# Batch norm folded into transposed weights, one order table per engine laid out anew, and every unit's layer 2 as a high and a low part

## The edit

- The weights of layers 1 and 2 come transposed from the host, so a unit's scale and shift are per-partition scalars: ScalarE scales each 128x128 block, TensorE transposes it back into PSUM, ScalarE copies the high part and VectorE subtracts for the low one. The trip of the batch-norm rows through DRAM, the three 0.5 MB spread loads and five full-width GpSimd passes are gone.
- All small inputs come in one table of one DMA.
- WHOLE is 0: no layer 2 is a float32 product; all 64 are in high and low part.
- The loop of rounds is gone: PLAN holds every engine's order to the end, in finer steps (halves of scores, key rows, values, transposes); the 32 stored products of layer 3 are spread nearly to the end.
- Loads: w2 ahead of chunk 4, each batch's own x behind its third chunk (x_own of batch 3 ahead of chunk 15), the output weights as soon as the last projections are done.

```diff
-WHOLE = UPB // 2
+WHOLE = 0
-    "fold": (8, 10, 12),
-    "low_weights": (13, 14, 25),
-    "pick": (0, 1, 2, 3, 5, 6, 7, 9, 15, 16, 17, 18, 20, 21, 22, 23),
-    "xn_first": (11, 19, 24, 26),
+    "params": (0,),
+    "pick": (1, 2, 3, 4, 6, 7, 8, 10, 11, 12, 13, 14, 15, 17, 18, 19),
+    "params_w1": (5,),
+    "xn_first": (9, 16, 20, 22),
+    "low_wo": (21,),
...
                 load_chunk(0)
-                sp.dma_start(consts[:], consts_in).then_inc(consts_loaded, 16)
+                sp.dma_start(table[:], table_in).then_inc(table_loaded, 16)
                 load_chunk(1)
...
                 sp.dma_start(wqk[:], wqk_in)...
+                sp.dma_start(w_T[W1][:], w_T_ins[W1]).then_inc(w_T_loaded[W1], 16)
+                load_chan(0)
                 load_own(0)
+                sp.dma_start(w_T[W2][:], w_T_ins[W2]).then_inc(w_T_loaded[W2], 16)
                 for k in range(RING, NCH):
                     load_chunk(k)
-                    if k == 5:
-                        sp.wait_ge(prm_ready, 1)
-                        sp.dma_start(bn_rows[0:2]..., prm[:, 5]).then_inc(bn_stored, 16)
-                        sp.dma_start(bn_rows[2]..., prm[0:E, 7]).then_inc(bn_stored, 16)
-                    if k == 6:
-                        sp.wait_ge(bn_stored, 32)
-                        for i, row in enumerate((0, 2, 1)):
-                            sp.dma_start(bn_bc[:, i]..., bn_rows[row]...to_broadcast([P, E * P])).then_inc(bn_bc_loaded[i], 16)
+                    if k % CPB == 2:
+                        load_chan(k // CPB)
+                        load_own(k // CPB)
...
-                def fold_weights(step):
-                    pool.tensor_tensor(w_raw[n][:], w_raw[n][:], bn_bc[:, step], op).then_inc(bn_bc_used, 1)
-                def low_weights(n):
-                    pool.tensor_tensor(w_lo[n][:], raw[:], w_hi[n][:].bitcast(F32), ALU.subtract)...
+                    if s == "weights_T":                                     # TensorE
+                        pe.wait_ge(w_scaled, HALVES * b + half + 1)
+                        for i in range(E // 2):
+                            mm = pe.transpose(weights_bank(b, half)[:, i * P:(i + 1) * P], w_T[b][:, half * E // 2 + i], ident)
+                        mm.then_inc(weights_T_full, 1)
+                    if s == "scale_weights":                                 # ScalarE
+                        act.wait_ge(prm_ready, 1)
+                        act.wait_ge(w_T_loaded[b], 16)
+                        for e in range(half * E // 2, (half + 1) * E // 2):
+                            op = act.activation(w_T[b][:, e], w_T[b][:, e], ACT.Identity, scale=scale_all[...], bias=add)
+                    if s == "low_weights":                                   # VectorE
+                        dve.tensor_tensor(w_lo[b][:, es]..., weights_bank(b, half), w_hi[b][:, es]..., ALU.subtract)...
...
-                for i in range(ROUNDS + 2):                                  # TensorE
-                    if i < ROUNDS:
-                        layer2(STORE + i)
-                    if i + 1 < ROUNDS:
-                        layer1(STORE + i + 1)
-                    if i == 0:
-                        first_of_layer3()
-                    for a in range(stored_by(i - 1), stored_by(i)):
-                        layer3_stored(a)
-                    if 1 <= i <= ROUNDS:
-                        layer3(STORE + i - 1)
+                    if s == "layer3_stored":
+                        layer3_stored(b)
+                    if s == "layer3":
+                        layer3(b)
```

More of the change, by code:

```diff
@@ new lines @@
+ADDED = tuple((b, j) for b in (0, 2, 1, 3) for j in range(HALVES))
+FIRST_OVER = STORE - (10 if WHOLE else 8)
+TABLE = {"ident": P, "column_of": HD, "centre": P, "prm": 5 * 2 * E, "bq": FH, "se1": R, "wr": E, "br": E, "se2": C}
+TABLE_AT = dict(zip(TABLE, np.cumsum([0] + list(TABLE.values())).tolist()))
+TABLE_COLS = sum(TABLE.values())
+PLAN = {
+    "wr_mean": (0,),
+    "sum": (1, 2, 3, 4, 5, 6, 7, 8, 20, 22, 25, 27, 29, 30, 35, 36, 42, 45, 47, 48, 59, 62, 75, 77, 91, 92, 93, 94,
+        96, 99, 102, 103),
+    "weights_T": (9, 10, 12, 13),
+    "proj": (11, 40, 82, 117),
+    "scores": (14, 15, 43, 44, 90, 95, 120, 121),
+    "key_rows": (16, 17, 49, 52, 97, 100, 126, 127),
+    "se1": (18, 57, 104, 132),
+    "se2": (19, 63, 107, 134),
+    "attn_T": (21, 66, 110, 137),
+    "values": (23, 24, 68, 74, 113, 114, 139, 140),
+    "x1_T": (26, 28, 72, 78, 124, 125, 142, 144),
+    "xn_T": (31, 32, 85, 86, 129, 130, 150, 151),
[3 rows of a table added]
+    "logits": (34, 89, 136, 147),
[3 rows of a table added]
+    "route_T": (153,),
+    "bo_rows": (168,),
+    "layer3_stored": (171, 172, 173, 175, 176, 178, 179, 182, 183, 185, 187, 188, 189, 190, 192, 193, 203, 208, 210,
+        211, 215, 220, 230, 231, 235, 236, 238, 239, 248, 261, 268, 270),
+    "layer3": (None,) * 32 + (195, 196, 197, 198, 201, 202, 204, 205, 224, 225, 226, 240, 241, 242, 243, 244, 247,
+        253, 254, 257, 260, 263, 265, 269, 275, 280, 283, 284, 287, 288, 289, 290),
+    "wr_centre": (0,),
+    "stats": (1, 2, 3, 5, 7, 8, 9, 10, 12, 13, 14, 15, 17, 18, 19, 20, 27, 30, 33, 34, 35, 36, 41, 43, 46, 47, 48, 51,
+        54, 55, 56, 57, 59, 60, 61, 64, 65, 69, 72, 73, 75, 78, 79, 82, 84, 85, 87, 93, 96, 97, 98, 101, 105, 108,
+        110, 117, 118, 120, 123, 125, 126, 130, 131, 132),
+    "prm_var": (4,),
+    "var": (6, 11, 16, 21, 38, 44, 52, 58, 68, 74, 83, 102, 104, 119, 127, 133),
+    "w1_sum": (22,),
+    "centre": (23, 70, 113, 140),
+    "low_weights": (24, 25, 28, 29),
+    "k_copy": (26, 76, 121, 150),
+    "top": (31, 32, 80, 81, 129, 134, 152, 153),
+    "gate_sum": (37, 39, 86, 90, 136, 138, 155, 157),
+    "se_in": (40, 91, 139, 158),
+    "se_relu": (42, 94, 141, 159),
+    "gate": (45, 100, 143, 161),
+    "x1": (49, 50, 107, 112, 147, 148, 166, 167),
+    "norm_t": (53, 114, 151, 169),
+    "xn_low": (62, 63, 122, 124, 160, 162, 175, 176),
[3 rows of a table added]
+    "logits_add": (67, 128, 164, 171),
+    "route_shift": (172,),
+    "route_share": (173,),
+    "weigh": (None,) * 32 + (184, 186, 189, 192, 193, 197, 202, 203, 209, 210, 214, 218, 219, 223, 227, 228, 232, 238,
+        241, 244, 247, 250, 251, 256, 258, 264, 265, 270, 273, 275, 279, 280),
+    "low2": (None,) * 32 + (187, 188, 191, 196, 199, 200, 205, 206, 211, 212, 216, 221, 225, 226, 231, 234, 235, 242,
+        243, 248, 249, 254, 255, 259, 262, 266, 268, 272, 276, 278, 281, 282),
+    "add_experts": (201, 204, 236, 237, 261, 263, 283, 284),
+    "prm_root": (0,),
+    "root": (1, 2, 3, 4, 16, 18, 23, 25, 29, 35, 38, 52, 55, 72, 76, 78),
+    "scale_weights": (5, 6, 8, 10),
+    "high_weights": (7, 9, 12, 13),
+    "q_copy": (11, 33, 68, 92),
+    "exp": (14, 15, 36, 37, 77, 79, 97, 98),
+    "se_exp": (17, 48, 84, 108),
+    "attn_T_copy": (19, 51, 87, 111),
+    "x1_copy": (20, 21, 60, 62, 101, 102, 114, 116),
+    "root_t": (22, 63, 93, 117),
+    "xn_rest": (24, 67, 96, 120),
+    "xn_copy": (26, 27, 71, 74, 105, 109, 124, 125),
[5 rows of a table added]
+    "high_wo": (104,),
+    "route_exp": (122,),
+    "route_copy": (127,),
+    "bo_copy": (140,),
+    "high2": (None,) * 32 + (141, 142, 144, 147, 149, 150, 153, 154, 155, 156, 159, 162, 165, 166, 168, 171, 172, 175,
+        176, 179, 180, 182, 184, 186, 188, 189, 191, 194, 196, 198, 199, 200),
+    "params": (0,),
[3 more added lines that the diff above has]
+    "low_wo": (21,),
+    "weigh_stored": (23, 24, 25, 26, 27, 28, 29, 30, 31, 32, 33, 34, 35, 36, 37, 38, 39, 40, 44, 45, 47, 48, 49, 50,
+        51, 52, 53, 54, 55, 56, 57, 58),
+    "add_bo": (41, 42, 43, 46),
+}
@@ L201, in build_program @@
         h1_lo = sb("h1_lo", [P, 2, BANK], F32R)
-        b2_col = sb("b2_col", [P, E])
         bo = sb("bo_sb", [E, C])
[L204 to L221, removed]
+        prm = sb("prm", [P, 3, 2 * E])
+        prm_var_sb = sb("prm_var_sb", [P, 2 * E])
+        prm_guess_sb = sb("prm_guess_sb", [P, 2 * E])
+        w1_sum_sb = sb("w1_sum_sb", [P, E])
         bn6 = sb("bn6", [P, 2, HEADS, 6])
@@ L263, in build_program @@
         route_rows_sb = sb("route_rows_sb", [TQ * E, P])
-        br_bc = sb("br_bc", [P, E])
-        wr = sb("wr_sb", [C, E])
         wr_centred = sb("wr_centred", [C, E])
+        ps = ctx.enter_context(nc.psum_tensor("ps", [P, 8, BANK], F32))
+        s_p, sb = scope()
+        xn_early = [sb(f"xn_{kind}0", [C, N], F32R) for kind in ("hi", "lo")]
+        w_T = [sb(f"w{n}_T_sb", [P, E, P]) for n in range(2)]
+        w2_whole = sb("w2_whole", [P, E, P]) if WHOLE else None
+        s_p.close()
+        xn_hi, xn_lo = ([early] + late for early, late in zip(xn_early, xn_late))
+        s_h, sb = scope()
+        ctx.enter_context(s_h)
+        h2 = [sb(f"h2_{i}", [P, BANK]) for i in reversed(range(STORE))][::-1]
+        s_r, sb = scope()
+        ring = sb("ring", [P, RING, HEADS * C * PAIR])
+        s_r.close()
+        s_v, sb = scope()
```

(129 more changed lines are left out.)

749 lines of the change are left out of this document (283 added, 466 removed), and 18 rows, old and new, of the table PLAN.

## The computation

```python
# x: (4, 128, 32, 256)
def conv(x, Wq, bq, Wk, W1, W2):          # attention among the 128 channels, 8 heads
    xp = transpose(x, (0, 1, 3, 2)); v = xp.reshape(B, C, F * T); xm = mean(xp, axis=3)
    q = xm @ Wq.T + bq; k = xm @ Wk.T     # split into 8 heads of 32, scaled
    w = softmax(einsum('bhcd,bhed->bhce', qh, kh))
    y = einsum('bhce,bhed->bhcd', w, vh)  # back to (B, C, T, F)
    s = sigmoid(relu(mean(y, axis=(2, 3)) @ W1.T) @ W2.T)
    return y * s[:, :, None, None]
def ffn(x, Wr, br, W1, ..., W2, ..., Wo, bo):   # 8 experts of 128
    w = softmax(mean(x, axis=0) @ Wr + br)      # the mean runs over the 4 batches
    h = relu(_bn(einsum('bfd,edh->bfeh', x, W1) + b1, g1, be1, m1, v1))
    h = relu(_bn(einsum('bfeh,ehk->bfek', h, W2) + b2, g2, be2, m2, v2))
    return einsum('bfed,fe->bfd', einsum('bfeh,ehd->bfed', h, Wo) + bo, w)
x = x + conv(_ln_c(x), ...)
t = tokens(x); t = t + ffn(_ln_t(t), ...)
```

## Baseline

| | us |
|---|---|
| three runs, median (lowest to highest) | 279.52 (274.73 to 279.93) |
| the profiled execution's own time | 275.98 |
| span of its slowest core (the eight: 266.6 to 274.2) | 274.2 |

### One profiled run, no edit

The page is one execution under the profiler, slowest core; times in us unless marked ns, Lnnn a source line. Parts: engine busy times, 40 slices in busy tenths (PEclk is TensorE's granted clock), DMA queues, the critical chain, the costliest instruction groups (busy, mean ns, idle before and its releaser), DMA issues.

```text
span 274.2 us, 4310 instructions; the slowest of 8 cores (266.6 to 274.2 us)
## 1 busy us (share of the span) xinstructions
PE 233.9 (85%) x1424; PEld 166.0 (61%) x1424; DVE 190.3 (69%) x506; ACT 119.5 (44%) x298; POOL 107.1 (39%) x158
## 2 busy tenths in 40 slices
PE   0065767666999999999999997999999999999994
PEld 0043625455768777688777764566767667667761
DVE  0674587796997979876666763356757778667685
ACT  1011034024574686558874884414333433433340
POOL 3226434188645222225000204999999700000000
PEclk9999999985899999999999998599999999999999
DMA  6999879984008993011000009900000011000022
GB/s 180 302 288 320 267 198 286 335 314 153 4 0 261 262 276 126 2 35 45 0 0 2 1 10 240 348 26 0 1 0 0 2 77 77 0 2 0 0 78 79
DMA packets 7726, 31.51 MB, mean 115 GB/s; under 512 B 1424, under 2 KB 1664, under 8 KB 5656
## 3 DMA queue, kind: packets, MB, share of 16 engines
q1 hardware_dynamic: 7704, 31.23, 36.5%
HBM read 29.09 MB, written 2.14 MB: 114 GB/s over the span
## 4 chain that ended last, share of the span: by engine, by line
PE 60%; DMA 14%; DVE 12%; ACT 5%; issue 3%; SPq 2%; POOL 2%; DVEq 0%; ACTq 0%; POOLq 0%
DMA ring<-x_pos 12%; PE ps L695 10%; PE ps L642 5%; PE ps L667 5%; PE ps L644 5%; PE ps L643 5%; PE ps L670 4%; PE ps L668 4%; DVE bn L993 3%; PE ps L788 3%; PE ps L709 2%; PE ps L706 2%; PE ps L707 2%; PE ps L748 2%; PE ps L617 2%
## 5 line engine op out<-in xcount | busy, mean ns | idle before, releaser
L831 ACT ACTIVATE h_hi<-ps 128x512 fp32r<-128x512 f32 x56 | 33.4, 596 | 61.3 <-PE ps L644 61.1
L946 DVE SCALAR_TENSOR_TENSOR h_lo<-ps,h_hi 128x512 fp32r<-128x512 f32 x56 | 38.5, 689 | 27.8 <-ACT h_hi L831 27.3
L993 DVE BATCH_NORM_STATS2 bn<-ring 128x6 f32<-128x256 f32 x128 | 44.7, 410 | 16.7 <-DMA ring<-x_pos 16.6
L599 POOL TENSOR_TENSOR h<-h,w_buf 128x512 f32<-128x512 f32 x32 | 39.9, 1275 | 12.1 <-DMA w_buf<-route_rows 12.1
L954 DVE SCALAR_TENSOR_TENSOR ps<-ps,b_col,w_buf 128x512 f32<-128x512 f32 x32 | 24.3, 758 | 15.8 <-PE ps L670 15.6
L695 PE MATMUL ps<-h,wo_raw 128*128 128x512 f32 x64 | 33.3, 612 | 0.0
L836 ACT ACTIVATE h<-ps,b_col 128x512 f32<-128x512 f32 x32 | 22.0, 689 | 19.1 <-PE ps L670 16.4
L617 PE MATMUL ps<-ring,pick 128*32 128x128 f32 x512 | 22.4, 328 | 7.0 <-POOL pick L528 6.9
L642 PE MATMUL ps<-xn_hi,w_hi 128*128 128x512 f32 x64 | 27.7, 432 | 0.1
L667 PE MATMUL ps<-h_hi,w_hi 128*128 128x512 f32 x56 | 24.8, 442 | 2.0 <-ACT h L836 1.6
L644 PE MATMUL ps<-xn_lo,w_hi 128*128 128x512 f32 x64 | 25.8, 403 | 0.0
(11 more groups left out here) (134 smaller groups left out, 428.3 us busy)
## 6 DMA issues: line engine op xcount, KB each, us to landing
ring<-x_pos SPq DMA_DIRECT2D x16, 1024.0 KB, 11.1
w_buf<-route_rows SPq DMA_DIRECT2D x8, 512.0 KB, 10.7
x_own<-x_own_in SPq DMA_DIRECT2D x4, 512.0 KB, 13.6
x<-x_chan SPq DMA_DIRECT2D x4, 512.0 KB, 14.2
out<-x SPq DMA_DIRECT2D x8, 256.0 KB, 2.1
bn_bc<-bn_rows SPq DMA_DIRECT2D x3, 512.0 KB, 9.1
w_raw<-w SPq DMA_DIRECT2D x2, 512.0 KB, 15.6
wqk_sb<-wqk_T SPq DMA_DIRECT2D x1, 512.0 KB, 14.7
```

Source lines behind the costliest of these rows:

```text
L599: pool.tensor_tensor(h2[u][:], h2[u][:], w_buf[:, e, columns(j)], ALU.mult).then_inc(stored_weighed, 1)
L831: act.activation(h1_hi[:, u % 2], z, ACT.Relu).then_inc(h1_hi_ready, 1)
L946: dve.scalar_tensor_tensor(h1_lo[:, u % 2], ps[:, bank1(u)], 0.0, h1_hi[:, u % 2].bitcast(F32), ALU.max, ALU.subtract).then_inc(h1_lo_read ...
L993: op = dve.bn_stats(bn6[:, k % 2, h], chunk_view(k)[:, h].rearrange("p c j -> p (c j)"))
```

## Measured

New time over old: 0.969, so faster.

The changed kernel takes 268.24 us (median of 5), the kernel before 279.52 us on the same chip: the ratio is 0.969, with a 95% interval of 0.962 to 0.975. Executions come in a fast and a slow state, and each ratio is estimated from the fast ones alone, so it need not be the quotient of the two medians (here 0.960). The profiled executions took 275.98 and 269.73 us, and the spans of their slowest cores are 274.2 and 267.9 us.

What follows compares the result with a forecast made beforehand. Batch supply bounds the kernel until the routing weights, then TensorE's fixed 32 rounds. From the profiled 276 us, 6 (routing weights sooner), 1.4 (products in three parts) and 2 (end) come off: about 267 us, 257 to 277 8 times in 10.

Steps and rivals of the forecast that it cites:

- Two limits, first the supply of batches and then TensorE: Whole kernel: batch supply bounds it until the routing weights are there, then TensorE with a fixed load of 32 rounds.
- Routing weights 6 us sooner, because the sync queue and GpSimd are relieved: Front: without the batch-norm detour, spread loads and GpSimd weight passes, less added w2 and VectorE work, the gain is 6 us.
- VectorE and the weight steps as the danger: Middle: VectorE sets the routing time and weight steps hold back batch 0, about 283 us; chance of slower 0.16.
- 1.4 us of TensorE from eight products in three parts: Rounds: a float32 product takes 0.86 us, one in three parts about 0.69; eight save 1.4 us of TensorE.
- 2 us at the end from spreading the stored products: End: 16.5 us from the last stored layer 3 product run without that filler; spreading it nearly to the end gives perhaps 2 us.

## Looking back

### Why the prediction was right, and which of its steps were not

**The main cause.** Two parts of the change carry the gain. The first is that the batch-norm rows no longer go through DRAM and GpSimd. A kernel before with only this trip left out (and with it batch norm's scale and shift) had a ratio of 0.970 (0.962 to 0.979), and its routing store, the mark at which the routing weights leave for DRAM, came at 154.9 us, 5.7 us sooner than on the same front with the trip. The second is the new order behind the routing weights: put alone on the old front it gave 0.979 (0.970 to 0.987), and TensorE's idle time from the routing store to its last matmul fell from 2.8 to 0.4 us. Both without the rest of the change, and without batch norm's scale and shift, took 266.08 us, and the whole change on the same chip 267.03 us. The transposed weights, the split of all of layer 2 and the finer steps in the front therefore earn nothing on top; the transposed weights are how the trip can go and the arithmetic stay. The two gains do not multiply in full: 0.970 times 0.979 is 0.950, and both together measured 0.961 (0.954 to 0.969).

**The total.** 267 us was forecast and 268.24 measured, and that the two are so close is in part luck. The forecast gave the front 6 us of 9.4. Between the slowest cores of the two profiled executions (274.2 and 267.9 us) the front gives 1.2 us and the stretch behind the routing store 5.1, most of it a fall of the clock that the forecast did not have.

**Two limits, first the supply of batches and then TensorE.** The forecast changed from one to the other at the routing weights. The traces put the change at some 75 us: from there to the routing store TensorE is idle for 0.8 to 1.6 us on every core of every kernel. What comes before 75 us and the length of TensorE's queue behind it set the routing time.

**Routing weights 6 us sooner, because the sync queue and GpSimd are relieved.** The size is right for the trip alone: 5.7 us on one chip, 3.3 us against the trace of the kernel before itself on another. The path is not the one that was put first. The sync queue did ask for two chunks 6.1 and 8.2 us sooner without the trip, but the statistics of the second of them ended only 0.6 us sooner; its pick on GpSimd, which had stood behind a folding pass of 2.4 us, ended 3.8 us sooner. On TensorE it shows as 2.3 us less idle time up to the store (34.9 to 32.6) and 3.9 us less busy time for the same products (126.2 to 122.3), with the clock at the lower level for 6.8 us instead of 13.7 (medians of the cores). The shares of store, loads and passes were not separated.

The change keeps less: its own front brings the store forward by 4.4 us where the old and the new front ran on one chip with the ends exchanged (160.6 to 156.2) and by 1.4 us between the two profiled executions of the kernels themselves (158.2 to 156.8). On the two chips where both were run, the old front without the trip is 1.3 and 1.6 us ahead of the new front. The old front also varies more between cores (156.9 to 162.7 us) than the new one (154.9 to 158.6), and the slowest core counts. In the new front VectorE does not wait for a chunk on the slowest core (16.6 us before), but it takes the batches in another order: batch 0 ends 6 us sooner, batches 1 and 2 ten us later, and batch 3, which alone sets the routing weights, 1.9 us sooner (medians of the last low part of each batch's norm: 70.3 to 64.2, 97.6 to 107.6, 133.1 to 142.9, 159.1 to 157.2).

**VectorE and the weight steps as the danger.** The forecast named VectorE as what could make the routing weights late, since it gets eight more low parts, together with the weight steps ahead of batch 0. VectorE is busy 4.3 us more up to the routing store (116.2 to 120.5 us), but taking the eight low parts away again did not bring the store forward: it came 3.1 us later, and the lag follows two extra copies on ScalarE and TensorE's longer products. So VectorE's load is not the limit there. The weight steps did not hold back batch 0, which ended 6 us sooner. What costs the new front its 1.3 to 1.6 us was not tested by a run. The traces show one candidate: its clock is at the lower level for 20 to 24 us before the routing store, that of the old front without the trip for 7 to 9 us (medians).

**1.4 us of TensorE from eight products in three parts.** This term is borne out. In the run that made the eight float32 again, each of them put TensorE's queue, which was full, back by 0.16 or 0.17 us, 1.3 us in all, and that lag stayed up to the end of the front. It counts in the routing time and not, as the sum has it, beside it. The kernel's time does not show it: that run had a ratio of 0.963 (0.957 to 0.969), the change 0.969 and 0.966 on other chips.

**2 us at the end from spreading the stored products.** The order behind the routing weights did gain 2.3 us on an undisturbed core (106.4 to 104.1 us from the routing store to the last matmul), but not in this way. The stored products do not reach nearer to the end: TensorE's last one starts 13.7 us ahead of it before and 18.6 after (the 16.5 us of the forecast are to the last one that stands on the chain). What went is idle time of TensorE, 2.8 us before and 0.4 after: two waits of 0.78 us where one layer 2 followed on another and ScalarE had still to read the PSUM bank of the first, and one of 0.86 us ahead of the last unit's layer 3. The new order puts a layer 1 between such layers 2, and other units' layers 3 ahead of the last one. The idle time goes with the order on either front: 2.7 to 2.8 us with the old one, 0.4 to 0.5 with the new one.

To this comes the clock: in the profiled execution of before three of eight cores fell to 1.2 GHz for 10.2 us behind those two waits and took 111.2 us, 4.8 more, and one of them ended last. Shorter falls of 3.4 us came behind a wait for the routing rows on two cores of the new front with the old order and on one core of the changed kernel. Counted together the clock fell on 5 of 24 cores in the three traces with the old order and on 1 of 40 in the five with the new one. That the waits bring the long fall is not shown, since 21 other cores had the same waits and kept the clock then. The slowest core decides, so this part of the gain is one of chance from run to run. The forecast did not have it at all, though the trace of before shows a clock of 0.67 from 60 to 75 us too.

### What to carry to other kernels

A small store that an issuing queue waits for, ahead of a large load, is worth a test, but the chain alone does not price it: here the loads behind it were asked for 6 to 8 us sooner without it, and the work on them started hardly sooner. Read what the whole detour costs by the mark that everything later hangs on, here the last chunk's sum, which is always 38 us ahead of the routing store, and take its parts out one by one where their shares matter. Look for the stretch in which an engine's queue is full: there a step on that engine moves everything behind it by its own length, 0.16 or 0.17 us for each longer product here. An order table wins by putting other units' work between two steps that wait for one another through a third engine. With eight cores under one time, compare marks core by core: a median hid that three cores had lost 4.8 us to the clock and five nothing.

### What was not expected of the hardware

Cores with the same instructions and the same waits differ in whether the clock falls: in the kernel before, core 3 was 8.31 of 10 us busy behind its own routing store and fell, core 7 was 8.32 us busy and stayed at 1.00. The fall cost 4.8 us where the clock stood at the lower level for 10.2 us, a little under half; the falls of 3.4 us cost 1.6 to 1.8 us beyond the wait ahead of them. And the stretch from the last sum to the routing store, which crosses all engines, repeats within 0.4 us over 64 cores of eight traces.
